# Sort keys written by SyncE's DMA instead of ScalarE, and one unread product more per rank step

## The chip, the cores and the metric

The kernel runs on one core of a Trainium2 chip. The metric is the device time of one execution in microseconds; the median of three timed runs of the kernel before is 10217.23 us (10207.2 to 10220.06). The trace comes from one more execution, taken with the hardware profiler, whose span is longer (see the section on the profile).

## The reference

A graph network with 6250 nodes of 160 numbers and 100,000 edges. Four layers follow one another; each takes rows of the nodes at the edges' sources, weighs them by small networks of the edges' attributes, sums them by the edges' destinations, and a layer norm closes it:

```python
x = _layernorm(x + _L0_gnn_ref(x, edge_attr_16, edge_attr_4, ..., edge_index), axis=-1)
x = _layernorm(x + _L1_gnn_ref(x, edge_attr_3, edge_attr_64, ..., edge_index), axis=-1)
x = _layernorm(x + _L2_gnn_ref(x, node_vec1, edge_attr_16, edge_attr_4, src, dst, ...), axis=-1)
x = _layernorm(x + _L3_gnn_ref(x, node_vec1, src, dst, edge_attr_4, edge_attr_64, ...), axis=-1)
```

In layers 0, 2 and 3 the sums go by destination, in layer 1 by source:

```python
agg = jax.ops.segment_sum(alpha * h, dst, num_segments=n)        # layer 0
agg = jax.ops.segment_sum(tp, src, num_segments=N) / DENOM       # layer 1
```

All of it is float32. The change concerns only the set-up ahead of layer 0, which sorts the edges into blocks of nodes so that these sums become products with one-hot matrices.

## The kernel before

**Set-up as a whole.** The first block of the program (from L706) has one stream of instructions for each engine; layer 0 begins when all five streams are through. The 100,352 edge slots lie as 128 partitions by T = 784 columns. An edge's key is its destination: the upper bits name one of 49 blocks of 128 nodes, the lower seven, plus one, are the sort key in the block.

**Rank steps.** VectorE and TensorE count the edges of each block (28 x 4 steps), then find each edge's place in the sorted order (`rank_vector` L473, `bucket_tensor` L545; again 28 x 4 steps of 7 columns). In a rank step VectorE makes the one-hot of a coming step (L425), adds it to what has passed (L481), multiplies the product of TensorE with its own one-hot (L486), sums that (L491) and writes the positions (L495). TensorE makes two products into the same bank: one with the triangular matrix (L564), one with the ones matrix (L566), 350 columns each; in the trace a product is two rows. The bank alternates between two, so TensorE is up to two steps ahead of L486. All this runs twice: first by destination, then by source.

**Placing.** As soon as ranks are there, GpSimd moves the edges' attribute rows to their places in `rec_dst` in HBM, in NCH = 56 chunks of CH = 14 columns. A column is one indirect DMA of 128 rows of 360 bytes (L830), 784 in all. For chunk k GpSimd waits for the rows, for the sort key in them, and for the ranks of its two rank steps. The rows stand in one of two buffers (`stage`); SyncE loads chunk k (L716) when chunk k - 2 of the same buffer has been placed. Behind the first two loads SyncE issues 44 DMAs that fill `rec_dst` with zeros (L723, which GpSimd awaits before its first placement), the loads of x (L724), node_vec1 (L725) and axes (L726); behind each later load of rows up to number 44 it issues a piece of the zero fill of `rec_src` (L732).

**The sort key.** Column 0 of each attribute row is overwritten by the sort key of its edge. ScalarE does this with one copy of 128 x 14 for each chunk (L790), after the chunk's rows have landed:

```python
nc.scalar.activation(stage[:, u, :, 0], key_of[0][:, k * CH:k * CH + CH], ACT.Copy).then_inc(keyed, 1)
```

ScalarE has other work in set-up as well: after key 36 (`begin` is 37) it waits for VectorE's `unit_step` (L757, which stands in VectorE's stream behind both rank loops, the pair tables and the weights), takes a square root (L794), and then does four steps of the first stage of layer 0's node work (`first_scalar`, with L638 to L657) behind each further key. The same stage has VectorE's part in `first_vector` (its last instruction per block is the copy L620) and TensorE's in `first_tensor`.

Of the kernel before, what the change touches and what calls it, by code (L numbers as in the profile page):

```python
# [65 lines left out]
def build(nc, ins, out, N, E, CH):  # L66
    fp32, i32 = mybir.dt.float32, mybir.dt.int32
    ALU, ACT, AX = mybir.AluOpType, mybir.ActivationFunctionType, mybir.AxisListType
    IOff = bass.IndirectOffsetOnAxis
    NB, NBX, T, NP = sizes(N, E, CH)  # L70
    LAST = N - (NB - 1) * P
    NCH = T // CH
    ACCW = max(NBX * 480, 16992 + 6 * T)
    ctx = ExitStack()
    with ctx:
# [6 lines left out]
        def sem(name):  # L82
            return ctx.enter_context(nc.semaphore(name))
# [124 lines left out]
        BK = [ps(f"bank{k}") for k in range(8)]  # L208
# [4 lines left out]
        x_in = sem("x_in")  # L213
# [4 lines left out]
        wprep = sem("wprep")  # L218
# [19 lines left out]
        key_of = [scratch(T), extras[:, :, 4]]  # L238
# [12 lines left out]
        LB = CC * WB  # L251
# [109 lines left out]
        unit_step = sem("unit_step")  # L361
        rooted_e = sem("rooted_e")
        PADPOS = float(1 << 24)
        pCount, pRank = BK[6][:, 0:LB], [BK[7][:, 0:LB], BK[5][:, 0:LB]]
        WPREP = 26
        keyed = sem("keyed")

        def weights_ready(ve):
            nc.vector.memset(efT[:, :, :], 0.0)
# [175 lines left out]
        def bucket_tensor(pe, s):  # L545
            def flat_hot(u):
                return eqb[:, u].rearrange("p c b -> p (c b)")

            if s:
                pe.wait_ge(off_step, OFF_STEPS)  # L550
            nc.tensor.matmul(pCount, ones[:, :], zrow, start=True, stop=False)
            with pe.Fori(0, NQ) as i:
                for u in range(4):
                    pe.wait_ge(count_hot[s].h, count_hot[s].done(i, u))
                    nc.tensor.matmul(pCount, ones[:, :], flat_hot(u), start=False, stop=False)\
                        .then_inc(count_added[s].h, 1)
            nc.tensor.matmul(pCount, ones[:, :], zrow, start=False, stop=True).then_inc(off_step, 1)
            pe.wait_ge(off_step, OFF_STEPS * (s + 1))
            with pe.Fori(0, NQ) as i:
                for u in range(4):  # L560
                    r = pRank[u % 2]
                    pe.wait_ge(rank_read[s].h, rank_read[s].free(i, u, 2))
                    pe.wait_ge(rank_hot[s].h, rank_hot[s].done(i, u))
                    nc.tensor.matmul(r, tril[:, :], flat_hot(u), start=True, stop=False)  # L564
                    pe.wait_ge(rank_passed[s].h, rank_passed[s].free(i, u, 1))
                    nc.tensor.matmul(r, ones[:, :], passed[:, u].rearrange("p c b -> p (c b)"),  # L566
                                     start=False, stop=True).then_inc(rank_before[s].h, 1)

        def table_of(pM, xnT, n, half=0):
            ts, tv_ = W[f"ts{n}"], W[f"tv{n}"]  # L570
# [135 lines left out]
        with nc.Block() as block:  # L706
            @block.sync
            def _(sp):
                start(sp)
                sp.dma_start(raw[0], A["dst"].rearrange("(p t) -> p t", p=P)).then_inc(keys_in[0], 16)  # L710
                sp.dma_start(raw[1], A["src"].rearrange("(p t) -> p t", p=P)).then_inc(keys_in[1], 16)

                def rows(i, u):
                    chunk = attrs_v[:, i, u] if isinstance(i, int) else \
                        attrs_v[:, bass.ds(i, 1), u].rearrange("p o c r -> p (o c) r")
                    sp.dma_start(stage[:, u], chunk).then_inc(attr_in[u], 16)  # L716

                for u in range(2):
                    rows(0, u)
                sp.wait_ge(zero_tile, 1)  # L720
                v = rec_dst.rearrange("(k p g) r -> k p (g r)", p=P, g=ZP * G)
                for k in range(NFILL):
                    sp.dma_start(v[k], zeros_t[:, 0:ZP * G * RD]).then_inc(fill_done[0], 16)  # L723
                sp.dma_start(X[:, :, :], A["x"].rearrange("(b p) f -> p b f", p=P)).then_inc(x_in, 16)  # L724
                sp.dma_start(a_rows[:, :], A["node_vec1"].rearrange("(b p) o -> b (p o)", p=P)).then_inc(x_in, 16)  # L725
                sp.dma_start(axes_raw, ins["axes"].rearrange("(p t) r -> p t r", p=P)).then_inc(axes_in, 16)  # L726
                w = rec_src.rearrange("(k p g) r -> k p (g r)", p=P, g=ZP * G)
                for k in range(2, NCH):
                    sp.wait_ge(placed[k % 2], k // 2 * (16 * CH))
                    rows(k // 2, k % 2)  # L730
                    if k - 2 < NFILL:
                        sp.dma_start(w[k - 2], zeros_t[:, 0:ZP * G * RS]).then_inc(fill_done[1], 16)  # L732
                sp.wait_ge(fill_done[1], 16 * NFILL)

            @block.vector
# [43 lines left out]
            @block.scalar  # L779
            def _(ac):  # L780
                ac.wait_ge(setup_zero, 1)
                for dst, src in loads:
                    ac.dma_start(dst, src, allow_slow_non_contiguous=dst.shape[-1] == 1).then_inc(weights_in, 16)
                first = first_scalar(ac)
                begin = NCH // 2 + 9
                ac.wait_ge(keys_split, 4)
                for k in range(NCH):
                    u = k % 2
                    ac.wait_ge(attr_in[u], 16 * (k // 2) + 16)
                    nc.scalar.activation(stage[:, u, :, 0], key_of[0][:, k * CH:k * CH + CH], ACT.Copy)\  # L790
                        .then_inc(keyed, 1)
                    if k == begin - 1:
                        ac.wait_ge(unit_step, 2)
                        nc.scalar.activation(norms[:, 1, :], norms[:, 0, :], ACT.Sqrt).then_inc(rooted_e, 1)  # L794
                        ac.wait_ge(wprep, WPREP)
                        ac.wait_ge(x_in, 32)
                    for n in range(4 * (k - begin), 4 * (k - begin) + 4):
                        if 0 <= n < NB + 7:
                            first(n)
                assert 4 * (NCH - begin) >= NB + 7  # L800
                for u in range(4):
                    ac.wait_ge(first_stored[u].h, first_stored[u].at(16 * len(range(u, NB, 4))))

            @block.gpsimd
            def _(po):
                nc.gpsimd.iota(bidx, pattern=[[1, WB]], base=0, channel_multiplier=0,
                               allow_small_or_imprecise_dtypes=True).then_inc(ramp_done, 1)
                nc.gpsimd.memset(ident[:, :], 0.0).then_inc(ramp_done, 1)
                nc.gpsimd.memset(tril[:, :], 1.0).then_inc(ramp_done, 1)
                po.wait_ge(ramp_done, 3)  # L810
                nc.gpsimd.affine_select(out=ident[:, :], in_=ident[:, :], compare_op=ALU.not_equal, fill=1.0,
                                        base=0, pattern=[[-1, P]], channel_multiplier=1).then_inc(ramp_done, 1)
                nc.gpsimd.affine_select(out=tril[:, :], in_=tril[:, :], compare_op=ALU.is_gt, fill=0.0,
                                        base=0, pattern=[[1, P]], channel_multiplier=-1).then_inc(ramp_done, 1)
                nc.gpsimd.iota(iota1[:, :], pattern=[[1, P]], base=1, channel_multiplier=0,
                               allow_small_or_imprecise_dtypes=True).then_inc(ramp_done, 1)
                nc.gpsimd.iota(jrow, pattern=[[1, NP]], base=0, channel_multiplier=0,
                               allow_small_or_imprecise_dtypes=True).then_inc(ramp_done, 1)
                for k in zeroed[:-1]:
                    nc.gpsimd.memset(W[k][:, :], 0.0)  # L820
                nc.gpsimd.memset(W[zeroed[-1]][:, :], 0.0).then_inc(setup_zero, 1)
                po.wait_ge(fill_done[0], 16 * NFILL)
                for k in range(NCH):
                    u = k % 2
                    po.wait_ge(attr_in[u], 16 * (k // 2) + 16)
                    po.wait_ge(keyed, k + 1)
                    po.wait_ge(ranked[0].h, 4 + (k + 1) * (CH // CC))
                    for c in range(CH):
                        t = k * CH + c
                        nc.gpsimd.indirect_dma_start(  # L830
                            out=rec_dst[:, :], out_offset=IOff(ap=pos_of[0][:, t:t + 1], axis=0),
                            in_=stage[:, u, c, 0:RD], in_offset=None,
                            bounds_check=NP * G * P - 1, oob_is_err=False).then_inc(placed[u], 16)
                for u in range(2):
                    po.wait_ge(placed[u], (NCH // 2) * 16 * CH)
# [1365 lines left out]
```

## Time and profile before

| what | us |
|---|---|
| median of the timed runs | 10217.23 |
| span of the profiled execution | 11452.3 |
| set-up in it (to 1750) | 1750 |
| layer 0 in it (1750 to 5795) | 4045 |
| the rest of it | 5657 |
| TensorE busy, whole span | 9344.8 (82%) |
| VectorE busy, whole span | 8777.9 (77%) |
| GpSimd busy, whole span | 6463.7 (56%) |

The profiled execution is 1235 us longer than the median of the timed runs, so a duration in the trace is one of an execution that was slower than those that are timed. PE stands for TensorE's products, PEld for its loads of weights, DVE for VectorE, ACT for ScalarE, POOL for GpSimd and SP for SyncE; a q behind the name is the engine's DMA issue. Times in the rows are microseconds from the start of the span. The granted clock PEclk is a share of TensorE's 2.4 GHz: 1.00 is that level, 0.50 is 1.2 GHz. What stands in brackets behind a row of the timeline is the idle time of the engine ahead of it and what ended it; "remote" is an event for which no recorded instruction stands, "issue" an end for which no event stands.

### The profile page before, as it was taken

To read this page: it belongs to the slowest core of one execution; us is meant where nothing else is said; L and a number is where in the kernel's file an instruction comes from. 1 tells how busy PE (TensorE), PEld (TensorE's weight loads), DVE (VectorE), ACT (ScalarE), POOL (GpSimd) and SP (SyncE) were. 2 spreads that over 40 slices of the span, in tenths; PEclk is the share of its full clock that TensorE was granted. 3 is DMA by queue.
4 is the path that set the end of the run, shared out by engine and by line. 5 is a ranking of instruction groups with operands and counts; after the bars stand their busy time and mean duration, and the time that the engine had idled before them with its cause. 6 is when DMAs were issued, how large, how long until landed. Compare 5 with 4: busy or idle time off the path is not lost. (4 is left out here: it accounts for less than half of the span.)

```text
span 11452.3 us, 246529 instructions
## 1 busy us (share of the span) xinstructions
PE 9344.8 (82%) x47028; PEld 6371.7 (56%) x47029; DVE 8777.9 (77%) x31527; ACT 6924.1 (60%) x26312; POOL 6463.7 (56%) x9546
## 2 busy tenths in 40 slices
PE   5236438999999999999988888877888888888887
PEld 2113227888888888888864444454333335444445
DVE  5128618999999999999978888854555556999885
ACT  0000027888888888888855555544666665666664
POOL 4660267777777777777535555522545553555551
PEclk7558759999999999999989999976999998999996
DMA  6330121222222222221123333331222233343333
GB/s 234 102 99 0 35 78 36 37 37 37 37 37 37 37 37 37 37 37 32 21 57 83 84 83 84 83 53 41 52 50 51 50 52 68 86 86 86 84 84 55
DMA packets 1597878, 692.02 MB, mean 60 GB/s; under 512 B 1378318, under 2 KB 1469386, under 8 KB 1597642
## 3 DMA queue, kind: packets, MB, share of 16 engines
q0 software_dynamic: 219136, 411.56, 15.3%
q1 hardware_dynamic: 1365416, 274.29, 13.1%
q10 hardware_dynamic: 13218, 4.99, 0.2%
q8 instruction: 37, 0.61, 0.0%
q14 instruction: 71, 0.58, 0.0%
HBM read 515.04 MB, written 171.77 MB: 60 GB/s over the span
## 5 line engine op out<-in xcount | busy, mean ns | idle before, releaser
L962 POOL DMA_INDIRECT shared<-table,rec x2640 | 2556.7, 968 | 2329.8 <-issue 998.3
L1037 PE MATMUL bank<-w_fc,hT 128*128 128x448 f32 x2640 | 1311.8, 580 | 179.3 <-ACT hT L980 100.5
L1045 PE MATMUL bank<-tp,oh 128*128 128x480 f32 (+1 forms) x2640 | 1347.1, 594 | 117.1 <-DVE tp L1121 50.7
L830 POOL DMA_INDIRECT rec_dst<-ACC x784 | 770.4, 983 | 952.6 <-issue 843.5
L996 ACT ACTIVATE tp<-tp,rec 128x64 f32<-128x64 f32 x3960 | 1015.8, 335 | 198.0 <-DVE tp L1092 110.4
L1031 PEld LDWEIGHTS bank<-efT,w_fc 128*128 128x128 f32 (+1 forms) x2640 | 460.4, 194 | 1106.0 <-ACT efT L975 644.2
L1695 ACT ACTIVATE shared<-bank 128x512 f32<-128x512 f32 x1760 | 942.0, 585 | 125.5 <-PE bank L1770 90.9
L1659 POOL DMA_INDIRECT gat<-table,rec x880 | 887.7, 1009 | 220.9 <-issue 202.3
L1646 POOL DMA_INDIRECT rec_src<-ACC x784 | 837.3, 1068 | 199.0 <-issue 191.2
L980 ACT ACTIVATE hT<-bank 128x128 f32<-128x128 f32 x1320 | 365.8, 277 | 954.0 <-PE bank L1031 471.5
L1037 PEld LDWEIGHTS bank<-w_fc,hT 128*128 128x128 f32 x2640 | 510.5, 200 | 763.2 <-issue 529.5
L1770 PE MATMUL bank<-ident,tp 128*128 128x128 f32 x7040 | 931.8, 276 | 3.4 <-DVE tp L1950 3.0
L1031 PE MATMUL bank<-efT,w_fc 128*128 128x128 f32 (+1 forms) x2640 | 592.9, 307 | 369.9 <-ACT efT L975 289.2
L1770 PEld LDWEIGHTS bank<-ident,tp 128*128 128x128 f32 x7040 | 829.6, 147 | 4.2 <-issue 3.6
L1132 DVE TENSOR_TENSOR ACC<-ACC,bank 128x480 f32 (+1 forms) x1320 | 811.1, 614 | 4.7 <-issue 2.7
L564 PE MATMUL bank<-ACC 128*128 128x350 f32 x448 | 250.4, 650 | 656.7 <-issue 455.1
L1099 DVE TENSOR_TENSOR shared<-shared,rec 128x288 f32<-128x288 f32 x1760 | 720.2, 451 | 0.0
L1779 PE MATMUL bank<-w_vvlin,shared 128*128 128x32 f32 x5280 | 712.5, 272 | 0.0
L1092 DVE TENSOR_TENSOR tp<-bank,shared 128x256 f32<-128x256 f32 x660 | 279.2, 423 | 563.8 <-ACT bank L986 270.4
L975 ACT ACTIVATE efT<-bank 128x128 f32<-128x128 f32 (+1 forms) x1320 | 353.9, 268 | 580.5 <-remote 285.4
L1045 PE MATMUL bank<-gat,oh 128*128 128x480 f32 (+1 forms) x1320 | 650.0, 575 | 47.6 <-issue 21.9
L1045 PE MATMUL bank<-shared,oh 128*128 128x480 f32 (+1 forms) x1320 | 651.0, 576 | 40.7 <-issue 20.5
(275 smaller groups left out, 25646.4 us busy)
## 6 DMA issues: line engine op xcount, KB each, us to landing
shared<-table,rec POOLq DMA_INDIRECT x2640
rec_dst<-tp SPq DMA_DIRECT2D x44, 900.0 KB, 24.3
ACC<-in_attrs SPq DMA_DIRECT2D x56, 637.0 KB
rec_src<-tp SPq DMA_DIRECT2D x44, 730.0 KB
efr<-rec_src SPq DMA_DIRECT2D x440, 64.0 KB
efr<-rec_dst SPq DMA_DIRECT2D x440, 64.0 KB
ACC<-in_attrs SPq DMA_DIRECT2D x196, 130.0 KB
rec<-rec_dst SPq DMA_DIRECT2D x1320, 10.0 KB
```

The source lines that it names most:

```text
L830: nc.gpsimd.indirect_dma_start(out=rec_dst[:, :], out_offset=IOff(ap=pos_of[0][:, t:t + 1], axis=0), in_=stage[:, u, c, 0:RD], in_offset=None,
L962: nc.gpsimd.indirect_dma_start(out=gatx[:, u, g, 0:L.row], out_offset=None, in_=tables[L.n][:, :], in_offset=IOff(ap=rec[:, u, g, L.idx:L. ...
L996: done = nc.scalar.activation(t[:, g, lo:lo + 64], t[:, g, 0:64], ACT.Copy, scale=rec[:, u, g, L.y + k:L.y + k + 1])
L1031: nc.tensor.matmul(pH, fc1[0:EW, :], efT[0:EW, u % 2, :], start=True, stop=True)\
L1037: nc.tensor.matmul(pW[u % 2][:, 0:448], hT[:, u % 2, :], fc2[:, :], start=True, stop=True)\
L1045: done = nc.tensor.matmul(pS[u][:, 0:TW], oh[:, u, g, :], products[u][:, g, 64:64 + TW], start=g == 0, stop=g == G - 1)
L1099: done = nc.vector.tensor_tensor(vy[:, g], ranges(row[:, g, 64:65], [[32, 3], [32, 3], [1, 32]]), ranges(rec[:, u, g, L.y:L.y + 1], [[2, 3 ...
L1132: nc.vector.tensor_tensor(row, row, pS[u][:, 0:TW], ALU.add).then_inc(kept.h, 1)
L1646: nc.gpsimd.indirect_dma_start(out=rec_src[:, :], out_offset=IOff(ap=srow_i[:, h, c, RS:RS + 1], axis=0), in_=srow[:, h, c, 0:RS], in_offs ...
L1659: nc.gpsimd.indirect_dma_start(out=gat[:, s4, g, :], out_offset=None, in_=tables[0][:, :], in_offset=IOff(ap=rec[:, s4, g, 1:2].bitcast(i3 ...
L1695: nc.scalar.activation(into[:, g, :], pT[g][:, :], ACT.Copy).then_inc(copied_.h, 1)
L1770: last = nc.tensor.transpose(pT[g][:, 128 * k:128 * k + 128], tp[:, slot, g, lo:lo + 128], ident[:, :])
```

## The change

Two things. First, the copies of L790 go from ScalarE, and with them the interleaving: ScalarE now waits for `unit_step` at once and runs its first stage in one piece. In their place SyncE issues for each chunk a DMA from `key_of[0]` to column 0 of the stage (`keys`, L719 of the changed kernel), after waiting for that chunk's rows; GpSimd waits for that DMA's semaphore, one for each buffer, instead of ScalarE's. Second, TensorE makes in each rank step a third product, ones matrix by the first 350 columns of `jrow`, into a bank that nobody reads in the rank loops.

```diff
-        pCount, pRank = BK[6][:, 0:LB], [BK[7][:, 0:LB], BK[5][:, 0:LB]]
+        pCount, pRank, pIdle = BK[6][:, 0:LB], [BK[7][:, 0:LB], BK[5][:, 0:LB]], BK[4][:, 0:LB]
...
-        keyed = sem("keyed")
+        keyed = [sem(f"keyed{u}") for u in range(2)]
...
                     nc.tensor.matmul(r, ones[:, :], passed[:, u].rearrange("p c b -> p (c b)"),
                                      start=False, stop=True).then_inc(rank_before[s].h, 1)
+                    nc.tensor.matmul(pIdle, ones[:, :], jrow[:, 0:LB], start=True, stop=True)
...
+                def keys(k):
+                    u = k % 2
+                    sp.wait_ge(attr_in[u], 16 * (k // 2) + 16)
+                    sp.dma_start(stage[:, u, :, 0], key_of[0][:, k * CH:k * CH + CH],
+                                 allow_slow_non_contiguous=True).then_inc(keyed[u], 16)
...
                 sp.dma_start(axes_raw, ins["axes"].rearrange("(p t) r -> p t r", p=P)).then_inc(axes_in, 16)
                 w = rec_src.rearrange("(k p g) r -> k p (g r)", p=P, g=ZP * G)
+                sp.wait_ge(keys_split, 4)
+                for k in range(2):
+                    keys(k)
                 for k in range(2, NCH):
                     sp.wait_ge(placed[k % 2], k // 2 * (16 * CH))
                     rows(k // 2, k % 2)
                     if k - 2 < NFILL:
                         sp.dma_start(w[k - 2], zeros_t[:, 0:ZP * G * RS]).then_inc(fill_done[1], 16)
+                    keys(k)
...
-                begin = NCH // 2 + 9
-                ac.wait_ge(keys_split, 4)
-                for k in range(NCH):
-                    u = k % 2
-                    ac.wait_ge(attr_in[u], 16 * (k // 2) + 16)
-                    nc.scalar.activation(stage[:, u, :, 0], key_of[0][:, k * CH:k * CH + CH], ACT.Copy)\
-                        .then_inc(keyed, 1)
-                    if k == begin - 1:
-                        ac.wait_ge(unit_step, 2)
-                        nc.scalar.activation(norms[:, 1, :], norms[:, 0, :], ACT.Sqrt).then_inc(rooted_e, 1)
-                        ac.wait_ge(wprep, WPREP)
-                        ac.wait_ge(x_in, 32)
-                    for n in range(4 * (k - begin), 4 * (k - begin) + 4):
-                        if 0 <= n < NB + 7:
-                            first(n)
+                ac.wait_ge(unit_step, 2)
+                nc.scalar.activation(norms[:, 1, :], norms[:, 0, :], ACT.Sqrt).then_inc(rooted_e, 1)
+                ac.wait_ge(wprep, WPREP)
+                ac.wait_ge(x_in, 32)
+                for n in range(NB + 7):
+                    first(n)
...
                 for k in range(NCH):
                     u = k % 2
-                    po.wait_ge(attr_in[u], 16 * (k // 2) + 16)
-                    po.wait_ge(keyed, k + 1)
+                    po.wait_ge(keyed[u], 16 * (k // 2) + 16)
                     po.wait_ge(ranked[0].h, 4 + (k + 1) * (CH // CC))
```

SyncE's stream at the end of the loads and at the first chunks of the loop, before:

```order
L724 DMA X<-in_x 128x50x160
L725 DMA ACC<-in_node_vec 50x128
L726 DMA shared<-in_axes 128x2352
L716 DMA ACC<-in_attrs 128x1274
L732 DMA rec_src<-tp 128x1460
L716 DMA ACC<-in_attrs 128x1274
L732 DMA rec_src<-tp 128x1460
```

The same place of the changed kernel, where L722 is the key DMA, L717 the load of rows and L742 the fill:

```order
L731 DMA X<-in_x 128x50x160
L732 DMA ACC<-in_node_vec 50x128
L733 DMA shared<-in_axes 128x2352
L722 DMA ACC<-ACC 128x14x1 x2
L717 DMA ACC<-in_attrs 128x1274
L742 DMA rec_src<-tp 128x1460
L722 DMA ACC<-ACC 128x14x1
L717 DMA ACC<-in_attrs 128x1274
L742 DMA rec_src<-tp 128x1460
L722 DMA ACC<-ACC 128x14x1
```

The keys of the first two chunks now stand behind the loads of x, node_vec1 and axes, and each later key behind its chunk's rows and fill.

TensorE's rank loop, from its second step on, before (L564 the triangular product, L566 the one with ones):

```order
L563 REGISTER_ALU
L564 MATMUL bank<-ACC 128x350
L566 MATMUL bank<-ACC 128x350
L563 REGISTER_ALU
L564 MATMUL bank<-ACC 128x350
L566 MATMUL bank<-ACC 128x350
```

The same two steps of the changed kernel, with the new product as L568:

```order
L563 REGISTER_ALU
L564 MATMUL bank<-ACC 128x350
L566 MATMUL bank<-ACC 128x350
L568 MATMUL bank<-ACC 128x350
L563 REGISTER_ALU
L564 MATMUL bank<-ACC 128x350
L566 MATMUL bank<-ACC 128x350
L568 MATMUL bank<-ACC 128x350
```

The new product stands behind the one whose semaphore VectorE awaits, and ahead of the next step's first.

## Rows read from the trace of the kernel before

**Rows 1.** The page's first line: span of the profiled execution.
```profile
span 11452.3 us, 246529 instructions
```
**Rows 2.** Busy time by stretch: stretch, length, engines' busy us, clock, DMA share, GB/s.
```profile
0.00:1750.00 1750.00, 716.20 (x1848) 396.37 (x1849) 755.52 (x1874) 95.50 (x402) 778.28 (x818) 0.64 0.28 90
1750.00:5795.00 4045.00, 3926.12 (x30208) 3488.40 (x30208) 3874.89 (x16209) 3476.49 (x12704) 3065.81 (x6048) 1.00 0.20 35
5795.00:11452.00 5657.00, 4702.45 (x14973) 2486.95 (x14972) 4147.54 (x13447) 3352.16 (x13207) 2619.64 (x2681) 0.90 0.35 69
```
**Rows 3.** Waits in set-up: waiting line, releaser, us in total, times, longest.
```profile
ACT ACC L794 <- DVE ACC L757: 514.6, 1, 514.6
...
DVE ACC L486 <- remote: 480.2, 58, 9.6
...
DVE ACC L486 <- issue: 52.2, 6, 9.8
```
**Rows 4.** Busy time of line L486 alone by stretch; x counts rank steps.
```profile
140.00:743.00 603.00, 28.64 (x56) 0.50 0.34 104
746.00:757.00 11.00, 1.56 (x3) 0.50 0.34 125
...
1013.00:1272.00 259.00, 55.77 (x109) 0.94 0.00 0
```
**Rows 5.** Timeline of one rank step while GpSimd places: start, duration, engine, line.
```profile
508.41 1.37 PE L566 MATMUL bank<-ACC 128*128 128x350 f32 x2
...
519.06 0.52 DVE L486 TENSOR_TENSOR ACC<-ACC,bank 128x350 f32<-128x350 f32 x1 [9.77 <-issue]
```
**Rows 6.** Timelines of TensorE and VectorE, 136 to 150 us.
```profile
137.17 0.85 PE L564 MATMUL bank<-ACC 128*128 128x350 f32 x2 [0.78 <-issue]
...
140.17 1.53 PE L564 MATMUL bank<-ACC 128*128 128x350 f32 x2 [1.57 <-issue]
...
139.52 0.52 DVE L486 TENSOR_TENSOR ACC<-ACC,bank 128x350 f32<-128x350 f32 x1 [0.57 <-PE bank L566]
```
**Rows 7.** Busy time by stretch: from the first placement to the clock's fall.
```profile
115.90:140.10 24.20, 14.27 (x40) 6.66 (x40) 20.70 (x51) 0.00 (x0) 18.72 (x19) 1.00 0.62 185
```
**Rows 8.** Busy time of line L830 alone by stretch; x counts placements.
```profile
115.00:334.00 219.00, 165.53 (x168) 0.56 0.40 121
```
**Rows 9.** Timeline of GpSimd in set-up and at the start of layer 0.
```profile
115.90 1.14 POOL L830 DMA_INDIRECT rec_dst<-ACC  x1 [108.82 <-DMA rec_dst<-tp]
...
152.85 0.97 POOL L830 DMA_INDIRECT rec_dst<-ACC  x1 [0.30 <-issue]
...
1324.03 0.97 POOL L830 DMA_INDIRECT rec_dst<-ACC  x1 [488.50 <-issue]
...
1729.18 0.97 POOL L830 DMA_INDIRECT rec_dst<-ACC  x1 [0.30 <-issue]
...
1751.79 1.00 POOL L1646 DMA_INDIRECT rec_src<-ACC  x1 [1.51 <-DMA ACC<-ACC]
```
**Rows 10.** Timeline of ScalarE: the keys of chunks 2 and 37.
```profile
140.83 0.23 ACT L790 ACTIVATE ACC<-ACC 128x14 f32<-128x14 f32 x1 [46.15 <-DMA ACC<-in_attrs]
...
1322.95 0.21 ACT L790 ACTIVATE ACC<-ACC 128x14 f32<-128x14 f32 x1
```
**Rows 11.** Line L620: count, duration min/median/max in ns, first and last start.
```profile
L620 DVE COPY ACC<-bank x49: 310/325/326, 1338.0 to 1630.0; 128x160 f32<-128x160 f32 x49
```
**Rows 12.** Timeline of SyncE's DMA issues, set-up and the start of layer 0.
```profile
90.57 0.46 SPq L724 DMA_DIRECT2D X<-in_x  x1
...
122.92 0.35 SPq L726 DMA_DIRECT2D shared<-in_axes  x1
135.53 0.34 SPq L716 DMA_DIRECT2D ACC<-in_attrs  x1
...
1748.19 0.65 SPq L1623 DMA_DIRECT2D ACC<-ACC  x1
```
**Rows 13.** DMA by 40 equal slices of 123.5 to 130.5 us: GB/s.
```profile
GB/s 146 40 129 418 72 133 183 22 76 398 133 613 192 391 237 506 395 376 376 484 231 645 215 554 173 284 322 132 251 99 87 0 16 54 0 235 66 16 33 0
```

More of the change, by code:

```diff
@@ L784, in _ @@
                 first = first_scalar(ac)
-                begin = NCH // 2 + 9
-                ac.wait_ge(keys_split, 4)
-                for k in range(NCH):
-                    u = k % 2
-                    ac.wait_ge(attr_in[u], 16 * (k // 2) + 16)
-                    nc.scalar.activation(stage[:, u, :, 0], key_of[0][:, k * CH:k * CH + CH], ACT.Copy)\
-                        .then_inc(keyed, 1)
-                    if k == begin - 1:
-                        ac.wait_ge(unit_step, 2)
-                        nc.scalar.activation(norms[:, 1, :], norms[:, 0, :], ACT.Sqrt).then_inc(rooted_e, 1)
-                        ac.wait_ge(wprep, WPREP)
-                        ac.wait_ge(x_in, 32)
-                    for n in range(4 * (k - begin), 4 * (k - begin) + 4):
-                        if 0 <= n < NB + 7:
-                            first(n)
-                assert 4 * (NCH - begin) >= NB + 7
+                ac.wait_ge(unit_step, 2)
[4 more added lines that the diff above has]
+                    first(n)
                 for u in range(4):
```

## The prediction

> **What bounds the kernel now.** I read the span against the times first. The profiled execution took 11452.3 us [rows 1], the median of the timed runs is 10217.23 us: 1235 us of the profile are not in the time that counts. So the first question is where they lie. The table of three stretches [rows 2] gives set-up (0 to 1750 us), layer 0 (4045 us) and the rest (5657 us). In layer 0 TensorE is busy 3926.12 us and in the rest 4702.45 us. Its idle time after set-up is therefore 119 + 955 = 1074 us. If all of that were missing in a timed run, 161 us would still have to come out of set-up; that all of it goes is not likely, so I expect several hundred.
>
> The waits of set-up [rows 3] show what could go. VectorE's L486, which picks the ranks out of the product, waits 480.2 + 52.2 = 532 us in all for a TensorE result that no recorded work explains. ScalarE waits 514.6 us at L794 for VectorE, and GpSimd sits idle for 488.50 us before its placement of 1324.03 [rows 9]. They are one chain: ranks late, VectorE late, ScalarE late, sort keys late, GpSimd idle.
>
> The steps of the rank loop come next [rows 4]. Without placing on GpSimd, 109 steps take 259 us, 2.4 us each. While GpSimd places, 56 steps take 603 us, 10.8 us each, at a granted clock of 0.50. One such step [rows 5]: the second product starts at 508.41 and is recorded with 1.37 us, but its reader begins at 519.06, 9.3 us after that record ends. I take this as a delay of TensorE's completions, which the lower clock does not explain, for two reasons. From 746 to 757 us, after a short pause of GpSimd, three steps fit into 11 us though the clock stands at 0.50 and GpSimd is placing again [rows 4]. And the delay comes before the clock falls: from 115.9 to 140.1 us the clock is 1.00, yet the L486 of 139.52 already waited 0.57 us for the product, and only the product of 140.17 is at the lower level, 1.2 GHz (1.53 us for its two rows) [rows 6, 7].
>
> GpSimd's placing is the other bound: 168 placements in 219 us [rows 8], that is 18.25 us for a chunk of 14. 56 chunks from 115.90 would end at 115.9 + 1022 = 1138, in the profile the last placement begins at 1729.18 [rows 9].
>
> **What I take for a timed run.** I remove the 532 us at L486. ScalarE, which wrote key 37 at 1322.95 [rows 10], writes it at 791. GpSimd reaches chunk 37 at 115.9 + 37 x 18.25 = 791. The two meet, so there is no hole in this replay, and GpSimd is never without a key. Set-up then ends about 21 us after the last placement (1750 less 1729), at 1159 instead of 1750: 591 of the 1235 us. The remaining 644 us are 6.6% of the 9702 us behind set-up, and fit into the 1074 us of idle time there. In this replay set-up is bound by GpSimd alone, from its first key to its last placement.
>
> **The change part by part.** *The product.* 224 more products of 350 columns, two recorded rows each, on the same weights as the product before. At 2.4 GHz the first product of a step takes 0.85 us for its two rows (the row of 137.17) [rows 6]. TensorE would spend at most 3 x 0.85 = 2.55 us in a step of 2.4 [rows 4]; as rows that follow one another overlap, it is less. Its bounds are 0 and about 0.2 us a step, 45 us over 224 steps. I take 0: even 45 us would lie beside GpSimd, because VectorE is far ahead of it (two rank steps, 4.8 us, feed a chunk of 18.25), and VectorE's chain would end at 791 plus the first stage. From ScalarE's release at 1323 to the last copy of that stage at 1630 it took 307 us in the profile, with all its delays [rows 10, 11], so at most 1098, against 1138 for GpSimd.
>
> The Trainium skill (TensorE: Matmul & The Clock Gate, Part 1: The HAM clock gate) says that a throttled clock is the default and that activity lifts it. By it the product would keep the clock up through the rank steps. As to the levels the trace agrees: 0.94 where a step takes 2.4 us, 0.50 where it takes 10.8 [rows 4]. As to cause and effect it does not: in rows 6 and 7 the delay is there before the clock falls.
>
> *The key.* ScalarE drops 56 copies of 128x14, 0.23 us each [rows 10]. That frees nothing that anyone waits for in the replay. SyncE gains 56 DMAs, each of 128 x 14 single floats, 1792 pieces of 4 bytes. No row shows such a DMA. The nearest is L1623: 512 pieces of 24 bytes inside SBUF, issued at 1748.19 and waited for until 1751.79, 3.6 us [rows 9, 12]. So 3.6 us if pieces cost nothing, 12.6 us if the time grows with their number. The load of X has 6400 pieces of 640 bytes; issued at 90.57, it was through with the axes load behind it by about 129.8, where the row of GB/s runs out [rows 12, 13]; that only says that thousands of pieces pass in tens of us. I take 7 us, nearer to the low end since a piece is smaller. What time is there? For chunk 2 the rows are asked for at 135.53, have landed when ScalarE starts at 140.83, and GpSimd begins the chunk at 152.85 [rows 9, 10, 12]. So 12.0 us are there for the key: 7 hidden, 12.6 not quite. The fill of rec_src, issued between rows and key, is in the 5.3 us already. The next DMA of SyncE is about 10 us away, so a longer issue blocks nobody. If the cover went, each us would cost 54 us, for 54 chunks.
>
> The Trainium skill (DMA: Bandwidth & Descriptors, Rules for kernel authors) says that a strided last dimension becomes one descriptor per element. By it the 1792 pieces are really moved one by one; no run here shows it for this shape. The sum by the proportional end of the bounds is the third rival.
>
> *The place in SyncE's queue.* This is the term that I count. Before, the first keys are there early, and GpSimd starts at 115.90 as soon as the fill of rec_dst has landed (its wait of 108.82 us names that DMA) [rows 9]. Now they stand behind the loads of X, node_vec and axes. SyncE issues the last of these only at 122.92 [rows 12], and the DMA engines are busy with X and axes until about 129.8 [rows 13]. A key DMA issued at 123.3 lands between 127 (3.6 us, passing the others) and 134 (behind them). GpSimd starts 11 to 19 us later; I take 133, +17 us. All later chunks hang on it one behind the other, so the end of set-up moves by the same 17 us.
>
> **Sum.** In a timed run 0 for the product, 0 for ScalarE, +17 for the late first key: 10217 + 17 = 10234 us, 0.17% more. About 0.2% (20 us) is what a measurement of this kernel can tell from no change. The case's own range is 10222 to 10256: the lower end with +11 and noise, the upper with 19 and some more for contention of 100,352 small pieces.
>
> **Rivals.** *The delay is in the timed runs too and the clock is its cause.* Then the product lifts the clock, rank steps take 2.4 us beside the placing, and the hole goes. Set-up ends at 133 + 1022 + 21 = 1176 instead of 1750: 9643 us. For it: the long steps are all at 0.50. Against it: the order of events in rows 6 and 7, the three quick steps at 0.50, and the 161 us that must be missing from set-up. Chance 0.08.
>
> *ScalarE's hole is in the timed runs, smaller.* If a placement costs only its 0.97 us and not the 0.30 between them [rows 9], a chunk takes 13.6 us, GpSimd reaches chunk 37 at 619 and would wait until 791. Then the change removes up to 172 us of waiting, but the first stage behind 791 becomes the end of set-up; before, its work ended by 791 + 19 x 13.6 = 1049, afterwards at about 980 with four blocks in 13.6 us, a gain of 70. So 10147 to 10217, middle 10182. It decides at 17.8 us a chunk: each us less opens 37 us. Against it: 0.97 us with 0.30 ahead of it is the same at 152.85, where TensorE has work, and at 1729.18, where it has none [rows 9]. Chance 0.22.
>
> *The key comes too late.* The key DMA takes more than the 12.0 us. At 12.6 us the loss is 0.6 x 54 = 32 us and 10266 in all; at 15 us 162 + 17, 10396. For it: proportional growth. Against it: a piece has a sixth of the bytes, and half of the 3.6 us may be fixed. This is the slower side; chance 0.12.
>
> *The delay is in the timed runs and grows with TensorE's instructions.* A step has 8 loads and products, and 12 with the new ones: 10.8 becomes 16.2 us, two of them 32 us for a chunk of 18. GpSimd then waits for ranks; VectorE's first rank loop ends up to 85 x 16.2 - 85 x 10.8 = 459 us later, which eats the 488 us of the hole: about 10200 to 10700. Chance 0.04. That set-up's end is not GpSimd's and nothing moves has 0.02; the forecast keeps 0.52.
>
> **How the numbers follow.** Faster by over 0.2%: 0.08 + 0.17 of the second rival = 0.25, with 0.01 of the rest 0.26. Slower: 0.20 of the forecast (19 us and more), 0.11 of the late key, 0.03 of the growing delay = 0.34. The same: 0.40. The range reaches to the second rival and to a key DMA of 13 us: 10130 to 10300.
>
> **What would show it.** In the profile after: first placement near 133; no hole of hundreds of us on GpSimd at chunk 37; key DMAs landed well before GpSimd needs them. If rank steps stay above 10 us while GpSimd places, the clock was not the cause, and if they rise towards 16 the delay grows with TensorE's instructions; at 2.4 us the first rival is right. A time of 9650 or one above 10300 makes the prediction wrong, as does a first placement at 116.

## The result and the profile after

The changed kernel takes 10231.78 us (median of 18 runs, 10222.72 to 10234.96), the kernel before on the same chip 10215.51 us (18 runs, 10207.2 to 10221.65). The ratio is 1.0014 with a 95% interval of 1.0008 to 1.002: 16 us more, 8 to 20 by the interval. The forecast was 17 us more.

The profiled execution of the changed kernel has a span close to its timed median, which that of before [rows 1] had not. From its page: the span, the DMA packets and the group of the placements (busy us, mean ns of one, idle time before them):

```profile
span 10230.0 us, 247423 instructions
...
DMA packets 1699127, 692.43 MB, mean 68 GB/s; under 512 B 1479566, under 2 KB 1570634, under 8 KB 1698890
L830 POOL DMA_INDIRECT rec_dst<-ACC x784 | 801.6, 1022 | 371.4 <-issue 368.1
```

The 371.4 us of idle time on GpSimd hold 124 us ahead of the first placement, and 0.32 us in the mean ahead of the other 783. There is no hole of hundreds of us, as the one of 488.50 in [rows 9].

By stretch (columns as in [rows 2]): set-up, 4045 us of layer 0, and the rest:

```profile
0.00:1197.40 1197.40, 747.11 (x2296) 440.87 (x2297) 749.59 (x1872) 82.96 (x345) 807.77 (x817) 0.79 0.47 132
1197.40:5242.40 4045.00, 3932.94 (x30207) 3496.41 (x30208) 3877.97 (x16209) 3471.96 (x12703) 3054.03 (x6049) 1.00 0.20 35
5242.40:10230.00 4987.60, 4465.03 (x14976) 2446.65 (x14974) 4129.09 (x13448) 3384.91 (x13209) 2622.07 (x2682) 0.94 0.39 79
```

Layer 0 holds 30207 rows of TensorE in 4045 us, as against 30208 in [rows 2]. Set-up ends at 1197 instead of 1750, and the rest is 669 us shorter than there. That is far more than the two timed kernels differ by, so it can't be read as the change's doing; the first experiment below says whose it is.

The timeline of GpSimd at the four places that [rows 9] show of before: first placement, start of chunk 2, last placement, first instruction of layer 0 (in brackets the idle time ahead, and what ended it):

```profile
131.21 1.14 POOL L830 DMA_INDIRECT rec_dst<-ACC  x1 [124.13 <-issue]
...
168.51 1.27 POOL L830 DMA_INDIRECT rec_dst<-ACC  x1 [0.30 <-issue]
...
1179.09 0.97 POOL L830 DMA_INDIRECT rec_dst<-ACC  x1 [0.30 <-issue]
1197.38 0.98 POOL L1659 DMA_INDIRECT gat<-table,rec  x1 [17.32 <-DMA efr<-rec_dst]
```

And of SyncE's issues, to set beside [rows 12]:

```profile
122.84 0.35 SPq L733 DMA_DIRECT2D shared<-in_axes  x1
123.31 3.94 SPq L722 DMA_DIRECT2D ACC<-ACC  x2
150.92 0.34 SPq L717 DMA_DIRECT2D ACC<-in_attrs  x1
...
155.83 0.65 SPq L722 DMA_DIRECT2D ACC<-ACC  x1
```

L722 is the key's DMA. The first two are issued at 123.31, behind x, node_vec1 and axes; the first placement follows at 131.21. For chunk 2 the key is issued at 155.83, and GpSimd starts that chunk at 168.51, having been idle for no more than between any two placements. The timeline puts "issue" beside the first placement's wait; the list of those who waited for L722 names it (us in total, times):

```profile
  POOL rec_dst L830: 127.5, 12
```

124.1 of the 127.5 us is the first placement, whose GpSimd would have sat idle until 115.9 in any case; the other eleven add up to 3.3 us, 0.3 each, which is the pause between placements.

### The profile page after: what moved, and what is told of

The parts are those of the page before. It is cut to its first block and busy times, and to the rows that moved or that the text cites. A ratio compares the mean times of both kernels' runs of the same rounds, so it can differ in the third digit from the quotient of the medians.

```text
span 10230.0 us, 247423 instructions
## 1 busy us (share of the span) xinstructions
PE 9145.1 (89%) x47476; PEld 6383.9 (62%) x47477; DVE 8756.7 (86%) x31527; ACT 6939.8 (68%) x26255; POOL 6483.9 (63%) x9546
## 2 busy tenths in 40 slices
DMA packets 1699127, 692.43 MB, mean 68 GB/s; under 512 B 1479566, under 2 KB 1570634, under 8 KB 1698890
## 5 line engine op out<-in xcount | busy, mean ns | idle before, releaser
L1045 PE MATMUL bank<-tp,oh 128*128 128x480 f32 (+1 forms) x2640 | 1282.8, 568 | 171.9 <-DVE tp L1121 165.8
L1037 PE MATMUL bank<-w_fc,hT 128*128 128x448 f32 x2640 | 1217.3, 543 | 3.1 <-ACT hT L980 3.1
L830 POOL DMA_INDIRECT rec_dst<-ACC x784 | 801.6, 1022 | 371.4 <-issue 368.1
L1695 ACT ACTIVATE shared<-bank 128x512 f32<-128x512 f32 x1760 | 942.2, 585 | 123.5 <-PE bank L1770 117.2
L1793 PEld LDWEIGHTS bank<-w_val,shared 128*128 128x128 f32 x5280 | 680.7, 192 | 0.0
L1045 PEld LDWEIGHTS bank<-tp,oh 128*128 128x128 f32 x2640 | 398.3, 191 | 451.8 <-issue 270.9
L861 ACT ACTIVATE tp<-t_sv,rec 128x64 f32<-128x64 f32 x2640 | 674.2, 342 | 3.5 <-DVE t_sv L1910 3.5
L861 ACT ACTIVATE tp<-vsv,rec 128x64 f32<-128x64 f32 x2640 | 674.4, 339 | 0.0
```

Source lines behind the costliest of these rows:

```text
L830: nc.gpsimd.indirect_dma_start(out=rec_dst[:, :], out_offset=IOff(ap=pos_of[0][:, t:t + 1], axis=0), in_=stage[:, u, c, 0:RD], in_offset=None,
L861: last = nc.scalar.activation(t[:, g, lo:lo + 64], s[:, g, :], ACT.Copy, scale=rec[:, u % 4, g, L.y + k:L.y + k + 1])
L1037: nc.tensor.matmul(pW[u % 2][:, 0:448], hT[:, u % 2, :], fc2[:, :], start=True, stop=True)\
L1045: done = nc.tensor.matmul(pS[u][:, 0:TW], oh[:, u, g, :], products[u][:, g, 64:64 + TW], start=g == 0, stop=g == G - 1)
L1695: nc.scalar.activation(into[:, g, :], pT[g][:, :], ACT.Copy).then_inc(copied_.h, 1)
```

## Experiments

Ratios and differences are taken against the kernel before on the same chip; its median was 10222.18 us beside the first four kernels, 10219.61 beside the last four. Lines of the changed programs are shifted by up to seven (the placement, L830, is L829 to L837).

### The kernel before, profiled once more

No edit. The question is whether the long rank steps, the 488 us hole and the 1235 us of [rows 1] belong to the kernel or to that one execution.

> The kernel before, unchanged, profiled once more. If the long rank steps of its first profile belong to every profiled execution of this kernel, the span is again near 11450 us, rank steps take 10.8 us beside the placing and ScalarE is released near 1323 us. If they belonged to that one execution, the span is near 10215 us, rank steps take 2.4 us, ScalarE is released near 784 us and GpSimd has no hole at chunk 37.

Measured: 10216.02 us. From its page, the span and the DMA packets:

```profile
span 10214.1 us, 246529 instructions
DMA packets 1597878, 692.02 MB, mean 68 GB/s; under 512 B 1378318, under 2 KB 1469386, under 8 KB 1597642
```

Its three stretches, columns as in [rows 2]:

```profile
0.00:1183.40 1183.40, 648.42 (x1848) 372.05 (x1849) 749.80 (x1872) 93.67 (x402) 808.72 (x816) 0.76 0.42 133
1183.40:5228.40 4045.00, 3936.92 (x30254) 3499.31 (x30255) 3880.22 (x16234) 3477.60 (x12722) 3061.67 (x6054) 1.00 0.20 35
5228.40:10214.00 4985.60, 4456.07 (x14928) 2436.80 (x14927) 4120.85 (x13423) 3386.80 (x13190) 2627.53 (x2676) 0.94 0.39 79
```

And line L486 alone in the stretch of [rows 4], columns as there:

```profile
140.00:743.00 603.00, 102.95 (x202) 0.90 0.36 108
```

The same program, and 202 rank steps where the first profile had 56, at a clock of 0.90 and not 0.50. (Both kinds of rank loop lie in the 202, by destination and by source, with a counting loop between them; so 603 / 202 is not the time of a step, which is 2.3 us.) So the delay of TensorE's completions belonged to that one execution, which was 11452.3 - 10214.1 = 1238 us longer: 565 us in set-up (1748 less 1183), none in layer 0, the other 673 behind it. That the same delay made the 673 too is likely, but not shown. ScalarE's longest waits of this kind there are these (first profile, from 5795 us on, columns as in [rows 3]):

```profile
ACT efT L975 <- remote: 285.4, 135, 4.2
ACT hT L980 <- remote: 229.3, 76, 5.2
```

None of the later profiles has a single wait put down to "remote". The end of set-up and the rest in the second profile are those of the changed kernel's, less 14 and 2 us.

The second profile also answers whether the lower clock makes a rank step long. In 21 steps between 112 and 743 us TensorE is at its 1.2 GHz level, as in the one that starts at 144.57 (granted clock 0.50 from 145.3 to 147.5):

```profile
144.57 0.52 DVE L486 TENSOR_TENSOR ACC<-ACC,bank 128x350 f32<-128x350 f32 x1
145.22 1.53 PE L564 MATMUL bank<-ACC 128*128 128x350 f32 x2 [1.26 <-DVE ACC L486]
146.54 1.37 PE L566 MATMUL bank<-ACC 128*128 128x350 f32 x2
146.80 0.51 DVE L486 TENSOR_TENSOR ACC<-ACC,bank 128x350 f32<-128x350 f32 x1
```

From one L486 to the next it is 2.23 us; the median of the 21 is 2.29, that of the steps at 2.4 GHz 2.33. The L486 of 146.80 starts before L566 has ended (147.91), because it reads the other bank, filled before. A step at the lower clock is no longer than another, with GpSimd placing beside it, so the clock alone doesn't make one of 10.8 us. These are single steps; for a longer stretch at 0.50 there are only the three quick steps of [rows 4].

The timeline of GpSimd in the same trace, first placement, start of chunk 37 and start of layer 0:

```profile
115.94 1.14 POOL L830 DMA_INDIRECT rec_dst<-ACC  x1 [108.86 <-DMA rec_dst<-tp]
...
823.25 0.97 POOL L830 DMA_INDIRECT rec_dst<-ACC  x1 [0.30 <-issue]
...
1183.45 0.99 POOL L1659 DMA_INDIRECT gat<-table,rec  x1 [17.87 <-DMA efr<-rec_dst]
```

And of ScalarE, key 36 and what follows it:

```profile
791.36 0.23 ACT L790 ACTIVATE ACC<-ACC 128x14 f32<-128x14 f32 x1 [20.77 <-DMA ACC<-in_attrs]
...
792.90 0.86 ACT L794 ACTIVATE ACC<-ACC 128x784 f32<-128x784 f32 x1
```

The bracket of 791.36 matters. ScalarE writes key 36 when that chunk's rows have landed, and goes on to the square root of L794 without any wait for VectorE: in the first profile this wait was 514.6 us [rows 3]. GpSimd begins chunk 37 at 823.25, 30 us after L794, with the ordinary pause ahead of it. So in this trace ScalarE is not what GpSimd waits for, before the change either.

### Each half of the change alone

Keys through SyncE's DMA, without the product (after, less one line):

```diff
-                    nc.tensor.matmul(pIdle, ones[:, :], jrow[:, 0:LB], start=True, stop=True)
```

> SyncE's DMA writes the keys, without the unread product. Theory of the late first key: all of the 16 us are here, ratio to the kernel before 1.0016, first placement near 131 us. Rival that the product costs the 16 us by longer rank steps: ratio 1.000. Where the profile goes: if the product is what keeps rank steps short in a profile, they are 10.8 us here beside the placing and the span is over 11000 us; if not, 2.4 us and a span near 10230 us.

The product, with the keys still on ScalarE (before, plus the same line and its bank):

```diff
+                    nc.tensor.matmul(pIdle, ones[:, :], jrow[:, 0:LB], start=True, stop=True)
```

> The unread product alone, ScalarE writes the keys. Theory of the late first key: no change, ratio 1.000 (0.9993 to 1.0007), first placement near 116 us. Rival that the product costs the time: ratio 1.0016. If the product is what keeps rank steps short in a profile, they are 2.4 us here and the span is near 10215 us.

Measured: keys alone 10234.23 us, ratio 1.0010 (1.0001 to 1.0019). Product alone 10221.53 us, ratio 1.0000 (0.9991 to 1.0009). In us that is 12 (1 to 19) for the keys and nothing (9 less to 9 more) for the product: the cost lies in the keys. Keys alone, the timeline of GpSimd at the first placement:

```profile
131.02 1.14 POOL L829 DMA_INDIRECT rec_dst<-ACC  x1 [123.94 <-DVE ACC L495]
```

The bracket names L495, VectorE's writing of positions, as the last event before it. That is not what GpSimd waits for: with the product alone, further down, the ranks are there for a first placement at 116.08. What differs is the key.

TensorE in two rank steps (L564 and L566 stand in each, the second left out here):

```profile
301.95 0.85 PE L564 MATMUL bank<-ACC 128*128 128x350 f32 x2 [0.90 <-DVE ACC L486]
...
304.24 0.85 PE L564 MATMUL bank<-ACC 128*128 128x350 f32 x2 [0.85 <-DVE ACC L486]
```

Busy time of PE, PEld, DVE, ACT and POOL, clock, DMA share and GB/s from 140 to 743 us:

```profile
140.00:743.00 603.00, 383.30 (x1032) 194.08 (x1030) 527.32 (x1205) 0.00 (x0) 462.20 (x442) 0.90 0.42 106
```

Product alone, the first placement:

```profile
116.08 1.14 POOL L831 DMA_INDIRECT rec_dst<-ACC  x1 [109.00 <-DMA rec_dst<-tp]
```

TensorE in two rank steps, where L568 is the product that nobody reads:

```profile
302.67 0.85 PE L564 MATMUL bank<-ACC 128*128 128x350 f32 x2 [0.31 <-DVE ACC L486]
...
303.95 0.76 PE L568 MATMUL bank<-ACC 128*128 128x350 f32 x2
304.96 0.85 PE L564 MATMUL bank<-ACC 128*128 128x350 f32 x2 [0.26 <-DVE ACC L486]
```

And the stretch from 140 to 743 us:

```profile
140.00:743.00 603.00, 478.88 (x1433) 258.95 (x1432) 525.44 (x1202) 7.35 (x32) 462.09 (x444) 0.95 0.36 107
```

The product does take TensorE's time: 478.88 - 383.30 = 96 us in these 603. But the distance from one L564 to the next is 2.29 us with it and without it, and the idle time in front of L564, which VectorE's L486 ends, shrinks from 0.85 to 0.26 us. From 110 to 780 us it is 173.6 us in 192 steps without the product and 74.0 in 204 with it. The product fills a pause that VectorE leaves.

The Trainium skill (TensorE: Matmul & The Clock Gate, Part 1: The HAM clock gate) says that activity is what lifts TensorE's clock. These two runs agree with it: 0.90 without the product, 0.95 with it. No time follows, since VectorE paces the steps at either figure.

### The first two keys ahead of the load of x

After, with the two keys moved to the place in front of x in SyncE's stream:

```diff
+                sp.wait_ge(keys_split, 4)
+                for k in range(2):
+                    keys(k)
                 sp.dma_start(X[:, :, :], ...)
                 ...
-                sp.wait_ge(keys_split, 4)
-                for k in range(2):
-                    keys(k)
```

> The changed kernel with the key DMAs of chunks 0 and 1 issued behind the zero fill and ahead of the load of x; all else as changed. Theory of the late first key: the first placement comes back to 116 to 119 us and the time with it, ratio to the kernel before 1.0000 to 1.0004. Rival that the 100,352 small pieces slow the placing all along, or that the product costs the time: ratio stays at 1.0014 to 1.0016.

Measured: 10217.47 us, ratio 0.9997 (0.9988 to 1.0006). The timeline of GpSimd at the first placement:

```profile
116.62 1.15 POOL L830 DMA_INDIRECT rec_dst<-ACC  x1 [109.53 <-issue]
```

And of SyncE at the two keys and the load of x:

```profile
90.62 22.64 SPq L722 DMA_DIRECT2D ACC<-ACC  x2
113.30 2.03 SPq L734 DMA_DIRECT2D X<-in_x  x1
```

The first placement is back at 116.62, 0.7 us behind that of before, and the 16 us are gone, with all 56 key DMAs and the product still there. Against keys alone on the same chip it is 17 us less, and the runs don't overlap: none with the early keys is above 10222.98 us, none of keys alone below 10227.17. So the loss was the place of two DMAs in SyncE's queue, as far as the interval tells (12 us less to 6 more than before). The price moved to where nobody pays it: SyncE holds the two issues for 22.64 us behind the zero fill, and the load of x starts at 113.30 instead of 90.65. Nothing reads x until ScalarE's first stage, some 670 us later. With this the changed kernel is equal to before, not better.

### More pieces for each key

After, with N more DMAs of the same shape, into tiles that nobody reads, in front of every key's DMA (N is 2, then 6; a wait for the preceding chunk's copies keeps them from piling up):

```diff
+                    if k:
+                        sp.wait_ge(spare_in, 16 * len(spare) * k)
+                    for d in spare:
+                        sp.dma_start(d[:, :, 0], key_of[0][:, k * CH:k * CH + CH],
+                                     allow_slow_non_contiguous=True).then_inc(spare_in, 16)
                     sp.dma_start(stage[:, u, :, 0], ...).then_inc(keyed[u], 16)
```

> The changed kernel, each key DMA preceded on SyncE by 2 more of the same shape into a tile that nobody reads: 5376 pieces a chunk instead of 1792. In the changed kernel's trace one key DMA has landed about 4 us after its issue and GpSimd needs it 12.7 us after. Theory that the cover is 12.7 us and each DMA adds about 2.9 us: 9.9 us, still hidden in the steady state; only the first chunk is later by up to 12 us; 10235 to 10248 us. Rival that small pieces slow the placing itself: another 10 us and more for each of the two, 10260 us and over.

> The same with 6 more, 12544 pieces a chunk. Theory: the key lands about 21 us after its first issue, some 8 to 9 us after GpSimd needs it, at each of 54 chunks: 450 us more and up to 25 us at the start, 10600 to 10750 us. If pieces run side by side and cost less each, it stays near 10250 us.

Measured: threefold 10230.33 us, ratio 1.0008 (0.9998 to 1.0017), no dearer than the changed kernel, so hidden as expected. It lies below the range, which had up to 12 us for the first chunk: the first placement is at 132.83, 1.6 us behind the changed kernel's. Sevenfold 10257.7 us, ratio 1.0037 (1.0024 to 1.0049): 38 us, where the theory had several hundred and its alternative (pieces side by side) a time near 10250. The sevenfold kernel's packets, from its page:

```profile
DMA packets 2306618, 694.89 MB, mean 68 GB/s; under 512 B 2087054, under 2 KB 2178122, under 8 KB 2306378
```

Its timeline of GpSimd: first placement, start of chunk 2, start of layer 0:

```profile
137.81 1.15 POOL L837 DMA_INDIRECT rec_dst<-ACC  x1 [130.72 <-issue]
...
175.87 0.97 POOL L837 DMA_INDIRECT rec_dst<-ACC  x1 [0.30 <-issue]
...
1221.76 0.99 POOL L1666 DMA_INDIRECT gat<-table,rec  x1 [17.50 <-DMA efr<-rec_dst]
```

SyncE for chunk 2, the six copies (L727) and the key (L729):

```profile
163.14 7.40 SPq L727 DMA_DIRECT2D spare<-ACC  x6
170.59 1.23 SPq L729 DMA_DIRECT2D ACC<-ACC  x1
```

All 56 DMAs of L729, from issue to landing:

```profile
DMA to landing us min/median/max: 3.2/4.3/5.3
```

And the idle time ahead of the placements that a key's DMA ended (us in total, times):

```profile
  DMA ACC<-ACC: 17.8, 26
```

The seven DMAs overlap. Each further one costs SyncE 1.23 us (7.40 / 6), and the last has landed 4.3 us after its issue: 170.59 + 4.3 = 174.9, that is 11.8 us after the first issue at 163.14. GpSimd reaches the chunk at 175.87. A sevenfold load thus takes 11.8 us, less than three times the 4.3 us of one, and just within the cover. What it costs over before is 1221.76 - 1183.45 = 38.3 us of set-up: 137.81 - 115.94 = 21.9 from the late first key, 17.8 less 26 ordinary pauses of 0.30 = 10.0 from keys that came too late, some 6 from other places. The expectation had counted 2.9 us for each further DMA; it is 1.2.

The packets also tell what one key is. After less before: 1699127 - 1597878 = 101,249 for 56 DMAs, 1808 each. Sevenfold less after: 607,491 for 336, again 1808 each, hence 1792 pieces and 16 more. The Trainium skill (DMA: Bandwidth & Descriptors, Rules for kernel authors) says that a strided last dimension becomes one descriptor for each element; these counts agree.

### Where ScalarE's hole begins

Before, with `begin`, the key in front of which ScalarE turns to the square root and its wait for VectorE, set to 30 and to 42 instead of 37:

```diff
-                begin = NCH // 2 + 9
+                begin = 30
```

> The kernel before with ScalarE's break after key 29 instead of key 36. In the changed kernel's profile ScalarE is released at 784 us and GpSimd's chunks are 18.75 us apart, so GpSimd would reach chunk 30 at 116 + 30 x 18.75 = 678 us and wait 106 us. Theory that GpSimd's placing bounds set-up in timed runs: 106 us more, 10300 to 10330 us. Rival that something else bounds set-up: no change. If the long rank steps of the first profile were in the timed runs, the release would be at 1323 us and the cost 7 chunks, 130 us and more on top of a hole that is there already.

> The kernel before with the break after key 41. GpSimd reaches chunk 37 at 116 + 37 x 18.75 = 810 us, after ScalarE's release at 784 us, so key 37 costs nothing in the kernel before. Theory: no gain, 10215 us, or up to 20 us more because the last steps of the first stage now stand behind the last keys. Rival that ScalarE's hole is in the timed runs: faster by what the hole takes, up to 70 us.

Measured: 30 gives 10308.31 us, ratio 1.0087 (1.007 to 1.0104), 89 us more; 42 gives 10220.0 us, ratio 1.0001 (0.9992 to 1.0011). With 30, the timeline of ScalarE at its keys 29 and 30:

```profile
661.97 0.23 ACT L790 ACTIVATE ACC<-ACC 128x14 f32<-128x14 f32 x1 [18.97 <-DMA ACC<-in_attrs]
...
779.21 0.86 ACT L794 ACTIVATE ACC<-ACC 128x784 f32<-128x784 f32 x1 [115.70 <-DVE ACC L757]
779.97 0.22 ACT L790 ACTIVATE ACC<-ACC 128x14 f32<-128x14 f32 x1
```

And of GpSimd at the start of chunk 30:

```profile
781.05 0.97 POOL L830 DMA_INDIRECT rec_dst<-ACC  x1 [87.43 <-issue]
```

With 42, ScalarE at its key 41 and the square root:

```profile
881.30 0.23 ACT L790 ACTIVATE ACC<-ACC 128x14 f32<-128x14 f32 x1 [18.03 <-DMA ACC<-in_attrs]
...
882.84 0.86 ACT L794 ACTIVATE ACC<-ACC 128x784 f32<-128x784 f32 x1
```

Two things follow. A hole of 87.43 us on GpSimd in set-up costs 89 us of the whole: GpSimd's placing bounds set-up in the timed runs, and its late start is paid in full (72 to 106 us by the interval). And VectorE is done at 779, so a `begin` of 37 (ScalarE there at 791) already lies behind it; moving it further back brings nothing, since there is no hole to close. The 106 us expected for 30 were too many by a sixth, in size and not in mechanism: GpSimd was ready for chunk 30 at 781.05 - 87.43 = 693.6 and not at 678, and VectorE was done at 779 and not at 784.

## Why the prediction was right, and where it was not

**The replay of set-up without the delay.** That the long rank steps of the first profile are not in a timed run holds, and so does the split that was read from it: 591 us in set-up and, as the remainder, 644 behind it were foretold, 565 and 673 measured. The end of set-up was put at 1159; it is 1183. The term that was off is the chunk's 18.25 us, taken from 115 to 334 us [rows 8], in the delayed execution. In the second profile of before, placing 784 columns took 1164.6 - 115.9 = 1048.7 us from first to last, 18.7 a chunk. The pauses are the same; a placement takes 1.02 us in the mean instead of 0.985 (165.53 / 168), and why is not shown. The change leaves this pace alone (1179.09 - 131.21 = 1047.9), so the error cancels in the difference.

One argument of the replay fails. It took the 1074 us of TensorE's idle time behind set-up as the most that could go there, and concluded that 161 us must come out of set-up. But TensorE's busy time behind set-up fell too: in the last stretch from 4702.45 to 4456.07, 246 us, at a clock of 0.94 instead of 0.90. With these the whole 1235 us would have had room there. That set-up was shorter is true by the second profile, and was not proven by this sum.

**"The two meet, so there is no hole."** The conclusion held, the margin did not. The replay had ScalarE's release and GpSimd's arrival both at 791, a margin of nothing, and the second rival got 0.22 for it. ScalarE passes at 791.36 to 792.90, but not held up by VectorE, and GpSimd starts chunk 37 at 823, 30 us later (a chunk of the first 37 takes 19.1 us, not 18.25). With `begin` at 42 the time stays. The second rival falls.

**The product at nothing.** Right, by its bounds and by its cover: 1.0000 (0.9991 to 1.0009) alone. The cover is closer than the one named, though. The prediction hid it beside GpSimd; it doesn't even reach VectorE, for whose L486 TensorE waits 0.9 us in the mean in 192 steps without it.

**The key's DMA, hidden.** Right that it is, and the cover was measured at 12.7 us (155.83 to 168.51) against 12.0. The term of 7 us was too long. A key lands a median of 4.1 us after its issue (keys alone, 2.8 to 6.6), and of 4.3 with six copies ahead of it; the figure of L1623, 3.6 us, was nearly the whole answer, and the upper bound of 12.6 us, in proportion to the number of pieces, is what seven such DMAs take together (11.8 us). The third rival falls, and its 0.12 with it.

**The late first key.** This is the term that made the sum, and it is confirmed from both sides. The first placement was foretold for 133, between 127 and 134; it is at 131.21, 15.3 us behind that of before. Set-up ends 13.9 us later (1197.38 against 1183.45), the span is 15.9 longer (10230.0 against 10214.1), the timed median 16.3. That the sum of 17 came within 1 us is in part luck: the first key was put at 133 within a bracket of 7 us, and the interval reaches from 8 to 20. With the two keys in front of x it is all gone. The first placement lies between the two cases put down, a key that passes the other loads (127) and one that lands behind all of them (134).

**What the prediction gave as a test, and got wrong.** "If rank steps stay above 10 us while GpSimd places, the clock was not the cause ... at 2.4 us the first rival is right." In the profile after, the steps take 2.3 us; 202 of them lie between 140 and 743 us:

```profile
140.00:743.00 603.00, 103.42 (x202) 0.96 0.43 107
```

By that sentence the product would have cured the delay, and 9643 us would have been due. But 202 lie in the same stretch of the kernel before, without the product, when it is profiled again. The test compared a profile of after with a profile of before that was disturbed; it needed a second profile of before to be a test. The prediction had itself concluded, further up, that the delay is in no timed run, from which 2.4 us follow for every kernel. The first rival falls by the second profile of before, which has no delay and shows that a step at 1.2 GHz is not longer; the fourth falls with it.

**What stays open.** Why TensorE's results came late in that one execution. None of the nine later profiles, one of them of the very same program, shows it, so no edit here could take it away or bring it back. The order in [rows 6, 7], the delay ahead of the clock's fall, and the steps at 1.2 GHz in the second profile speak against the clock; what it was instead, no trace shows.

## What to carry to other kernels

Set the span of a profiled execution beside the timed median before reading any wait in it: where they differ by 12%, the largest waits on the page may belong to that execution alone, and a second profile of the same kernel settles it. When work moves from a compute engine to a DMA queue, price the first transfer by what stands ahead of it in that queue, not only the steady state: 56 DMAs were free, the place of the first two cost 16 us, and they were free again ahead of a load that nobody needed yet. One more product on an engine that waited for another in each step cost nothing here, since it fitted into that pause, and bought nothing either, though the granted clock rose from 0.90 to 0.95.

## What the runs showed of the hardware

- One execution of a kernel on one core took 11452 us under the profiler with results of TensorE that came up to 9.8 us late, and 10214 us the next time, with the same instructions; its layer 0 was not longer in the one than in the other (4045 us).
- A DMA of 1792 single floats inside SBUF landed a median of 4.1 us after its issue; each of seven of them in a row took SyncE 1.2 us, and the seven (12,544 pieces) took 11.8 us.
- A rank step with TensorE at 1.2 GHz took a median of 2.29 us (21 steps of the second profile of before), one at 2.4 GHz 2.33.
- Issued behind the 44 DMAs of a zero fill, two such DMAs held SyncE's queue for 22.64 us; behind the load of x and axes, for 3.94 us. In the middle of set-up one takes 0.65 us.
- One more product of 350 columns in each step lifted the granted clock of the stretch from 0.90 to 0.95; the step stayed at 2.29 us.
